# Scan input, gate input and projected rows kept in PSUM, and the two accumulated sums joined on PE

**Profiler page.** The page is one execution under the profiler, slowest core; times in us unless marked ns, Lnnn a source line. Parts: engine busy times, 40 slices in busy tenths (PEclk is TensorE's granted clock), DMA queues, the critical chain, the costliest instruction groups (busy, mean ns, idle before and its releaser), DMA issues.

```text
span 2436.7 us, 37719 instructions
## 1 busy us (share of the span) xinstructions
PE 1929.3 (79%) x11592; PEld 1091.3 (45%) x11592; DVE 1805.7 (74%) x4542; ACT 1611.8 (66%) x3141; POOL 1595.7 (65%) x1169
## 2 busy tenths in 40 slices
PE   2777788888897889888898979888888889765543
PEld 1333445454544545454544445454545445443331
DVE  2369797979788897969787896979797888765100
ACT  2445586777777786767777676868777786656321
POOL 0000166867777786868677786868687777777874
PEclk8988999999999999989999999989899999865555
DMA  3240526474656556474746565474746465445344
GB/s 118 76 120 22 135 57 139 94 159 105 138 116 151 115 138 140 97 181 91 159 101 135 108 148 127 106 172 92 174 98 144 104 157 117 102 71 115 62 87 83
DMA packets 353524, 283.38 MB, mean 116 GB/s; under 512 B 48064, under 2 KB 323248, under 8 KB 351024
## 3 DMA queue, kind: packets, MB, share of 16 engines
q1 hardware_dynamic: 251952, 200.69, 28.7%
q0 software_dynamic: 101376, 80.29, 22.9%
HBM read 121.46 MB, written 119.28 MB: 99 GB/s over the span
## 4 chain that ended last, share of the span: by engine, by line
PE 32%; DVE 27%; ACT 18%; issue 10%; POOL 6%; DMA 4%; SPq 2%; POOLq 0%; DVEq 0%; ACTq 0%
PE psum L1593 9%; PE psum L1618 7%; DVE hots L1462 5%; POOL acc_dram L1053 5%; DVE DH L1347 3%; DMA acc_dram<-Y,IDA 3%; DVE XS L1378 3%; ACT L1085 2%; PE psum L1820 2%; DVE hots L1526 2%; DVE XS L1380 2%; ACT hots L1189 2%; ACT XS L1145 2%; PE psum L1627 2%; PE psum L1761 1%
## 5 line engine op out<-in xcount | busy, mean ns | idle before, releaser
L1053 POOL DMA_INDIRECT acc_dram<-Y,IDA x512 | 833.2, 1627 | 206.4 <-issue 190.1
L1033 POOL DMA_INDIRECT G<-rows_dram,IDX x512 | 583.1, 1139 | 522.1 <-issue 420.7
L1462 DVE TENSOR_SCALAR_CACHE_REDUCE hots<-A,cand 96x384 f32<-96x384 f32 x720 | 400.7, 604 | 14.6 <-ACT A L1178 10.3
L1593 PE MATMUL psum<-SQ,m_all 128*128 128x384 f32 x576 | 230.1, 524 | 36.8 <-ACT SQ L1095 28.1
L1593 PE MATMUL psum<-U,m_all 128*128 128x384 f32 x576 | 234.6, 540 | 11.9 <-DVE DH L1329 6.1
L1575 DVE TENSOR_TENSOR Y<-psum,GT 128x256 f32<-128x256 f32 x256 | 108.1, 422 | 178.4 <-PE psum L1820 160.6
L1811 PE MATMUL psum<-PH,w1s 128*128 128x288 f32 x512 | 197.6, 470 | 33.9 <-DVE hots L1529 16.7
L1095 ACT ACTIVATE SQ<-psum 128x768 f32<-128x768 f32 x144 | 115.7, 803 | 121.3 <-PE psum L1593 102.7
L1618 PE MATMUL psum<-stack,wconv 96*32 96x384 f32 x1536 | 173.4, 588 | 18.7 <-DMA stack<-XS 18.7
L1200 ACT ACTIVATE PH<-psum 128x256 f32<-128x256 f32 x256 | 97.1, 379 | 135.4 <-PE psum L1805 132.8
L1820 PE MATMUL psum<-w2s,PH 128*128 128x128 f32 x1024 | 173.1, 296 | 0.0
(11 more groups left out here) (204 smaller groups left out, 4561.8 us busy)
## 6 DMA issues: line engine op xcount, KB each, us to landing
stack<-XS SPq DMA_DIRECT2D x384, 100.0 KB
rows_dram<-XT SPq DMA_DIRECT2D x16, 1296.0 KB
X<-in_x SPq DMA_DIRECT2D x16, 1152.0 KB, 6.6
acc_dram<-zero_dram SPq DMA_DIRECT2D x16, 1152.0 KB
acc_dram<-XT SPq DMA_DIRECT2D x16, 1152.0 KB
FT<-acc_dram SPq DMA_DIRECT2D x96, 192.0 KB, 3.3
FB<-acc_dram SPq DMA_DIRECT2D x96, 192.0 KB, 4.0
out<-OT SPq DMA_DIRECT2D x96, 192.0 KB
```

The lines of the kernel that those rows point to most:

```text
L1033: nc.gpsimd.indirect_dma_start(G[e % NG][:, c, :], None, rows_dram[of], bass.IndirectOffsetOnAxis(IDX[of][:, col:col + 1], 0)).then_inc(ga ...
L1053: nc.gpsimd.indirect_dma_start(acc_dram[to], bass.IndirectOffsetOnAxis(IDA[of][:, col:col + 1], 0), Y[e % NY][:, c, :], None, compute_op=A ...
L1462: last = v.tensor_scalar((GT1, EQ1, P1)[i], A[:], cand[:, i + 1:i + 2].bitcast(F32), 0.0, ALU.is_ge, ALU.add, accum_out=cnt[:, i:i + 1])
L1593: last = mm(psum[:, 2 * ps + a, 0:CH], weights, src[:, at + a * CH:at + (a + 1) * CH], start=True, stop=True)
```

**Starting point.**

| | before |
| --- | --- |
| time, median of 3 runs | 2440.52 us (2426.18 to 2444.47) |
| profiled execution, its own time | 2438.46 us |
| its span | 2436.7 us |
| busy: PE / DVE / ACT / POOL | 1929.3 / 1805.7 / 1611.8 / 1595.7 us |
| chain that ended last, by engine | PE 32%, DVE 27%, ACT 18%, issue 10%, POOL 6%, DMA 4% |
| busy from 1080 to 1217 us, one step of 137 us | PE 118.45, DVE 112.24, ACT 100.42, POOL 101.35 us |
| busy from 1255 to 1272 us | PE 16.06, DVE 16.72, ACT 12.63, POOL 14.56 us |
| mean granted clock of PE | 0.886 of full speed |

**Computes.**

```python
u = to_seq(silu(conv(xin)), k)                       # four directions k, 32 channels each
dt, Bm, Cm = split(einsum('bdl,rd->brl', u, Wx))
delta = softplus(einsum('brl,dr->bdl', dt, Wdt) + dtb)
dA = exp(delta * A)
dBu = (delta * u) * Bm
h = scan(dA, dBu)                                    # h[l] = dA[l] * h[l-1] + dBu[l]
y = h * Cm + Dp * u
y = layernorm(y, nw, nb) * silu(z)                   # the gate
xm = layernorm(concat(y @ Wout) * skip_scale * xh * se) @ proj_w + proj_b
x = x + xm
...
gating, index = top_k(softmax(layernorm(t) @ gate_weight), 288)
out = t.at[index].add(gating * (gelu(t_ln[index] @ w1 + b1) @ w2 + b2))
```

**Modification.**

`du` multiplies the B row in PSUM by U, in place, and `dbu` multiplies that by DH, in place; so `spread_b` comes ahead of `du`. `scan` reads its input from PSUM, in two instructions of 384 columns, the second of which takes its start from the first. `spread_c` writes the bank that the scan reads, so it waits for the scan. `yn` and `pr` write PSUM in place, and `g` and `x2` read them there. `join` is gone: `flip` multiplies FT and FB each by the identity and sums both in PSUM. In the list of calls `spread_b` and `decay` follow `delta`, `dbu` follows `du`, `spread_c` follows `scan`, and `g` follows `yn` for the second and third third. The diff without the removed names:

```diff
     def fetch(n):
         if fin:
             eng.fetch(s, n, k_flip[n - 2])
-
-    def join(n):
-        if fin:
-            eng.join(s, n)
...
     q.count(s, 4, ka)
     m.delta(s, 0)
+    m.spread_b(s, 0)
+    m.decay(s, 0)
     total(4)
...
     m.z(s, par, 2, 0)
     m.du(s, 0)
+    m.dbu(s, 0)
     total(5)
...
     turn_mixed(1)
     turned_mixed(1)
-    m.spread_b(s, 0)
     m.clamp(s, 2)
...
     decide(7)
     m.delta(s, 1)
+    m.spread_b(s, 1)
+    m.decay(s, 1)
     q.count(s, 8, ka)
...
     turn(4)
     gather(7)
-    m.dbu(s, 0)
-    m.decay(s, 0)
     layer1(2)
...
     layer1(4)
     blend(0)
-    m.spread_b(s, 1)
     q.ahead(s, 8)
...
     gelu(0, 2)
     m.du(s, 1)
+    m.dbu(s, 1)
     layer2(4)
     m.scan(s, 0)
+    m.spread_c(s, 0)
     q.count(s, 9, ka)
     summed(0)
     scatter_mixed(0)
-    m.spread_c(s, 0)
     weigh(4)
     m.delta(s, 2)
+    m.spread_b(s, 2)
+    m.decay(s, 2)
     total(9)
     layer2(5)
-    m.spread_b(s, 2)
     fetch(0)
...
     turned(5)
     scale_mixed(1)
-    m.dbu(s, 1)
-    m.spread_c(s, 1)
     layer2(6)
...
     m.yc(s, 0)
     m.du(s, 2)
+    m.dbu(s, 2)
     q.normalise(s, 0)
...
     q.ahead(s, 10)
     decide(10)
-    m.dbu(s, 2)
-    m.decay(s, 1)
-    m.decay(s, 2)
     m.scan(s, 1)
+    m.spread_c(s, 1)
     raw(1)
...
     q.count(s, 11, ka)
     turn(6)
-    m.spread_c(s, 2)
     scatter(4)
...
     turned(7)
     m.scan(s, 2)
+    m.spread_c(s, 2)
     layer1(6)
...
     layer1(7)
     before(7)
-    join(0)
     flip(0)
...
     q.ahead(s, 13)
     decide(13)
-    join(1)
     flip(1)
...
     m.var2(s, 2)
     m.yn(s, 1)
+    m.g(s, 1)
     rest(2)
...
     q.ranks(s)
     turn(10)
-    m.g(s, 1)
     q.places(s)
...
     turned(10)
     m.yn(s, 2)
+    m.g(s, 2)
     f.var1(nxt, 0)
...
     f.cen1(nxt, other, 1)
     f.sq1(nxt, 1)
-    m.g(s, 2)
     kh0 = q.bank7()
...
     f.xn(nxt, other, 0)
     f.cen1(nxt, other, 2)
-    join(3)
     flip(3)
...
     layer1(10)
     before(10)
-    join(2)
     flip(2)
...
     scatter(15)
     m.x2(s, par, 0)
-    join(4)
     flip(4)
...
     before(15)
     put(4)
-    join(5)
     flip(5)
...
             def du(self, s, t):
+                dve.wait_ge(S["bc_pe"], done(s, t))
+                v.tensor_tensor(slot(psum, t), slot(psum, t), halves(U[:, third(t)]), ALU.mult).then_inc(S["du"], 1)
+
+            def dbu(self, s, t):
                 dve.wait_ge(S["delta"], done(s, t))
-                v.tensor_tensor(DU[:, third(t)], DH[:, third(t)], U[:, third(t)], ALU.mult).then_inc(S["du"], 1)
-
-            def dbu(self, s, t):
-                dve.wait_ge(S["bc_pe"], done(s, t))
                 dve.wait_ge(S["du"], done(s, t))
-                v.tensor_tensor(halves(DU[:, third(t)]), halves(DU[:, third(t)]), slot(psum, t),
-                                ALU.mult).then_inc(S["dbu"], 1)
+                v.tensor_tensor(slot(psum, t), slot(psum, t), halves(DH[:, third(t)]), ALU.mult).then_inc(S["dbu"], 1)
             def scan(self, s, t):
                 dve.wait_ge(S["decay"], done(s, t))
                 dve.wait_ge(S["dbu"], done(s, t))
-                if t:
-                    wait(dve, S["h"], done(s, t - 1))
-                v.tensor_tensor_scan(DH[:, third(t)], CL[:, third(t)], DU[:, third(t)],
-                                     DH[:, t * TL - 1:t * TL] if t else 0.0, ALU.mult, ALU.add).then_inc(S["h"], 1)
+                for a in range(2):
+                    at = t * TL + a * CH
+                    if at:
+                        wait(dve, S["h"], both(s, t) - 2 + a)
+                    v.tensor_tensor_scan(DH[:, at:at + CH], CL[:, at:at + CH], psum[:, 2 * t + a, 0:CH],
+                                         DH[:, at - 1:at] if at else 0.0, ALU.mult, ALU.add).then_inc(S["h"], 1)
             def hc(self, s, t):
                 dve.wait_ge(S["cc_pe"], done(s, t))
-                dve.wait_ge(S["h"], done(s, t))
+                dve.wait_ge(S["h"], both(s, t))
                 v.tensor_tensor(halves(DU[:, third(t)]), halves(DH[:, third(t)]), slot(psum, t),
...
             def yn(self, s, t):
                 dve.wait_ge(S["rstd2"], done(s, t))
-                v.scalar_tensor_tensor(halves(CL[:, third(t)]), slot(psum, NORM2[t]), V["onorm_w"], halves(RS[t % 2][:]),
+                v.scalar_tensor_tensor(slot(psum, NORM2[t]), slot(psum, NORM2[t]), V["onorm_w"], halves(RS[t % 2][:]),
                                        ALU.mult, ALU.mult).then_inc(S["yn"], 1)
...
             def g(self, s, t):
                 dve.wait_ge(S["yn"], done(s, t))
                 dve.wait_ge(S["zs"], done(s, t))
-                v.scalar_tensor_tensor(CL[:, third(t)], CL[:, third(t)], V["onorm_b"], ZS[:, third(t)],
+                v.scalar_tensor_tensor(halves(CL[:, third(t)]), slot(psum, NORM2[t]), V["onorm_b"], halves(ZS[:, third(t)]),
                                        ALU.add, ALU.mult).then_inc(S["g"], 1)
...
             def pr(self, s, t):
                 dve.wait_ge(S["proj_pe"], done(s, t))
                 dve.wait_ge(S["rstd3"], done(s, t))
-                v.tensor_tensor(halves(CL[:, third(t)]), slot(psum, TAIL[t]), halves(RS[t % 2][:]), ALU.mult).then_inc(S["pr"], 1)
+                v.tensor_tensor(slot(psum, TAIL[t]), slot(psum, TAIL[t]), halves(RS[t % 2][:]), ALU.mult).then_inc(S["pr"], 1)
             def x2(self, s, par, t):
                 dve.wait_ge(S["pr"], done(s, t))
-                v.scalar_tensor_tensor(X[par][:, third(t)], CL[:, third(t)], proj_c, X[par][:, third(t)],
+                v.scalar_tensor_tensor(halves(X[par][:, third(t)]), slot(psum, TAIL[t]), proj_c, halves(X[par][:, third(t)]),
                                        ALU.add, ALU.add).then_inc(S["x2"], 1)
...
                                 ALU.mult).then_inc(S["bank6_clear"], 1)
-            def join(self, s, n):
-
-                wait(dve, fetched[n % 2], (s - 3) * 96 + (n // 2 + 1) * 32)
-                v.tensor_tensor(FT[n % 2][:], FT[n % 2][:], FB[n % 2][:], ALU.add).then_inc(S["joined"], 1)
-
         image_steps(Vector())
...
             def spread_c(self, s, t):
-                pe.wait_ge(S["dbu"], done(s, t))
+                pe.wait_ge(S["h"], both(s, t))
                 full(t, M["WCC"], U, t * TL).then_inc(S["cc_pe"], 1)
...
             def yc(self, s, t):
...
                 pe.wait_ge(S["u"], done(s, t))
                 if t == 2:
-                    pe.wait_ge(S["yn"], done(s, 0))
+                    pe.wait_ge(S["g"], done(s, 0))
                 for a in range(2):
...
             def cen1(self, b, par, t):
                 if t == 0:
                     wait(pe, x_loaded[par], (b + (2 - par)) * 8)
-                    wait(pe, S["yn"], b * TH - 1)
+                    wait(pe, S["g"], b * TH - 1)
                 elif t == 1:
...
             def var1(self, b, t):
                 pe.wait_ge(S["sq1"], done(b, t))
                 if t == 0:
-                    wait(pe, S["yn"], b * TH)
+                    wait(pe, S["g"], b * TH)
                 else:
...
                     wait(pe, *((S["ln2"], done(s)) if last_image else (S["xn"], both(s + 1, 1))))
                 elif t == 1:
-                    wait(pe, *((S["yn"], done(s)) if last_image else (S["ln1"], done(s + 1))))
+                    wait(pe, *((S["g"], done(s)) if last_image else (S["ln1"], done(s + 1))))
                 else:
-                    wait(pe, *((S["yn"], done(s)) if last_image else (S["xn"], both(s + 1))))
+                    wait(pe, *((S["g"], done(s)) if last_image else (S["xn"], both(s + 1))))
                 seq = CL[:].rearrange("p (h w) -> p h w", w=WW)
...
             def flip(self, s, n, k):
                 wait(pe, S["bank6_clear"], k - 1)
-                wait(pe, S["joined"], (s - 3) * FU + n + 1)
+                wait(pe, fetched[n % 2], (s - 3) * 96 + (n // 2 + 1) * 32)
                 for c in range(3):
-                    last = nc.tensor.transpose(bank6[:, c * 128:c * 128 + 128], FT[n % 2][:, c, :], M["IDENT"])
+                    tile = bank6[:, c * 128:c * 128 + 128]
+                    mm(tile, FT[n % 2][:, c, :], M["IDENT"], start=True, stop=False)
+                    last = mm(tile, FB[n % 2][:, c, :], M["IDENT"], start=False, stop=True)
                 last.then_inc(S["bank6_pe"], 1)
```

More of the change, by code:

```diff
@@ L163 @@
     gather = turn_mixed = turned_mixed = turn = turned = layer1 = before = gelu = layer2 = weigh = scatter = nothing
-    fetch = join = flip = flipped = put = clear = nothing
+    fetch = flip = flipped = put = clear = nothing
 IDLE = Program()
@@ L889, in whole @@
              "bank6_pe bank6_clear bank7_pe bank7_clear "
-             "matched at_match scaled spare pool_turn sp_turn acc_stored cleared joined rows_stored slots_stored slots_loaded").split()
+             "matched at_match scaled spare pool_turn sp_turn acc_stored cleared rows_stored slots_stored slots_loaded").split()
     S = {n: ctx.enter_context(nc.semaphore("m_" + n)) for n in names}
```

**After the run.** Run time went up by 7.2%.

The changed kernel takes 2614.73 us (median of 4 runs, 2601.96 to 2616.93) against 2442.49 us of before on the same chip: 1.0718 times the time, interval 1.065 to 1.0786. That is 172 us slower, where 30 us were forecast.

What follows compares the result with a forecast made beforehand. PE and VectorE were taken to bound the kernel together. Per step +0.8 (scans), +2.6, +2.0, +1.2 (flips), less about 3 (joins) and slack, gave about +2 us, +30 us over 15 steps: 2470 us, range 2425 to 2510.

Steps and rivals of the forecast that it cites:

- B spread: On PE, ahead of two of the search's totals: 1.3 to 1.56 us after delta, VectorE idle about 1.3 us twice a step.
- C spread: On PE, waiting for the scan with PE's queue behind it: after the third scan, layer 1 and flip about 2 us later.
- a decision waits for nothing after delta: In the search before the change: the decision had no wait once the delta pass was done.
- Split scans: On VectorE, each scan as two of 384 columns with a wait between: +0.2 to +0.3 us each, 0.8 us a step.
- Joins and flips: Six VectorE joins a step removed, about 3 us; six float32 matmuls replace three transposes on PE, +0.8 us a flip.
- a flip is roughly level on the path: On the path, the added PE matmuls replace a join of 0.54 us: roughly level, +0.2 us a flip, +1.2 a step.
- Whatever slack absorbs: In the sum per step, an unsized deduction for added waits hidden by slack, leaving about +2 us a step.
- The way to the other side: VectorE alone sets the step, new waits fall into existing ones, 40 us of work vanishes: 2405 us; over 1% faster 0.18.

**Why the prediction was wrong.**

**The main cause.** The kernel is slower by 172 us (2614.73 against 2442.49 us) because moved calls make three in-order queues wait on one another in the stretch that holds the scans. With only the calls moved (the B spread and decay behind delta, dbu behind du, the C spread behind the scan) and every instruction in its old form, the kernel took 1.0658 times the time of before; the whole change took 1.0718. VectorE's wait for PE ahead of the search's decisions was 70.6 us before, 173.7 us with only the calls moved and 211.2 us in the changed kernel. Some 1.5 per cent are left to the new forms and how they act with the moves, and were not run apart.

**The step that failed: the largest term of the moves was not in the sum.** The prediction counted two terms for them, 2.6 us a step for a B spread ahead of two totals and 2 us for the C spread. It did not count `decay`, which moved as well, in ScalarE's list. With `decay` alone moved the kernel took 2516.78 us, 84 us more than before, or 5.6 us a step over 15 steps. In two of its three new places ScalarE had just used another table: 46 table loads more, of 1.283 us each, counting those of the silu that then had to reload. At the third third it also stood idle for `delta` (35.8 us in all in that run, 56.7 us in the changed kernel; none before). The copies that PE needs for the experts stood behind it, the search's total stood behind those on PE, and VectorE behind the total. The Trainium skill, page "ScalarE: Activation LUTs", section "What ACT_TABLE_LOAD costs", puts a load at about 1283 ns for every set; the trace agrees to the nanosecond.

**B spread: the size came out near, the count did not.** The prediction had a B spread go ahead of two totals a step, at 1.3 us each. By the lists it goes ahead of three: those of decisions 4, 8 and 9. Against the kernel with `decay` alone moved, the one that moves the B spread and dbu too is slower by 1.7, 1.5 and 1.7 us in the intervals that end with these three decisions (3 to 4, 7 to 8, 8 to 9; mean of ten steps), and faster by 1.6 us from 4 to 5. The moves of the B spread, decay and dbu together cost 121 us (2553.85 against 2433.03 us). Less the 84 us of decay alone, some 37 us are left: 2.5 us a step over 15 steps, near the 2.6 forecast. That is a difference of two runs and not a run of its own, and since the third wait is offset by what is gained from 4 to 5, the near hit is in part luck. The reading that a decision waits for nothing after delta held for decision 9; decision 8 waited 0.38 us.

**In the changed kernel** the waits ahead of decisions 8 and 9 are longer than 1.3 us: 3.90 and 2.54 us in the step read. Ahead of the first, PE waited 1.10 us for delta, and then the spread took 2.09 us and layer 1 1.17 us at the low clock. The second total stood behind a B spread that waited for its delta and also ran at the low clock.

**A term that no line of the prediction had: the granted clock.** From decision 7 to 9 the clock was 1.00 (2.4 GHz) before in each of ten steps, and 0.69 or 0.79 after, as part of each stretch ran at 1.2 GHz. PE waited 1.10 us for delta and 1.64 us for ScalarE in it, and the four records of a spread then took 2.09 us in place of 1.46, and layer 1 1.17 in place of 0.65. The Trainium skill, page "TensorE: Matmul & The Clock Gate", section "HAM oscillation — how this bites in real kernels", tells of a kernel that falls back to the low clock at each wait for a transfer between its bursts of matmuls; the trace agrees in that the low clock comes back in every step, with waits for VectorE and ScalarE in place of a transfer. But not every wait is followed by it. With decay alone moved, waits on PE of 1.97 and 1.25 us in one stretch left the clock at 1.00. So what lowers it in this stretch stays open.

**How much is clock and how much is wait** was not isolated by a run, but the traces give bounds. With decay alone moved, half the steps ran from decision 7 to 9 at 1.00 and still took 12.4 to 12.5 us in place of 9.9 to 10.2; the others, at 0.86 or 0.87, took 12.6 to 12.8. In the changed kernel 5.7 of the 12 us that a step loses from decision 3 to 11 are in intervals at 1.00. In the rest, from decision 7 to 9, PE's mean busy time rose from 8.20 to 12.04 us for the same calls, so an estimate of the clock's share there is up to 3.8 us of the 6.4 us lost.

**C spread: right in kind, too small and at another scan.** The prediction had 2 us a step, behind the third scan. With it alone moved the kernel took 2465.82 against 2421.43 us, 44 us or 3 us a step, with 2.8 us of it between decisions 10 and 11. PE stood waiting behind the second scan (1.31 us in the step read, with layer 1 behind it). Behind the third it did not wait for the scan.

**Split scans, right in work.** Forecast +0.2 to +0.3 us each; the busy time rose from 85.9 to 96.0 us over 48 thirds, 0.21 us each. What it costs in time was not run apart.

**Joins and flips, near by counting the joins twice.** The sum has +0.2 us for each of six flips, and that is already 0.8 us of flip less 0.54 us of join; then it takes off about 3 us a step for the joins again. That makes 1.8 us a step less, or 27 us over 15 steps. With only the join and flip changed the kernel was 23 us faster (0.9904 times the time). So the number came near, but the reasoning that a flip is roughly level on the path was wrong: it gained.

**"Whatever slack absorbs" was too much.** The terms of 6.6 us a step, less 3 us of joins, were cut from 3.6 to 2 us for slack. VectorE worked 16.72 of 17 us in the scan stretch before, so there was next to none of it there. The step grew from 132.4 to 136.6 us to 144.4 to 145.7 us, about 10 us in the mean of ten.

**The way to the other side** (VectorE's work sets the step) does not hold: its busy time fell from 1805.7 to 1790.2 us and the time rose by 172 us.

**What to carry to other kernels.**

When a change moves calls in a list that several in-order engines share, price each moved call on each engine that takes it: what it waits for, what stands behind it there, and for ScalarE which table was in use. Here one call of 0.93 us (`decay`), made three times a step and moved ahead in the list, cost 84 us over the run. Where the data flow forces such a move, as PSUM in place did with the B row, its waits are part of its price, and putting the calls back alone trades part of them for others: the changed kernel with the B spread, decay and dbu at their old places was still 4.8 per cent slower than before, in place of 7.2.

**What the runs showed of the hardware that was not expected.**

With the joins gone from VectorE, and three transposes a flip on PE replaced by twice as many ordinary float32 matmuls, PE's granted clock was higher. With only that changed, the stretch from the last decision of a step to the first of the next ran at 0.96 to 0.98, where it had 0.89 to 0.95 before. PE had about 36 more records there and was busy 65.1 to 66.8 us against 63.6 to 67.7 us, and the stretch took 75.0 to 76.6 us in place of 75.3 to 79.1. Whether the clock rose for the kind of matmul, for their number or for the shorter waits is not shown, as no run changed one of them alone. Two of these stretches of before (length, then busy of PE, PE's weight loads, DVE, ACT, POOL; then the granted clock of PE, the DMA share, GB/s):

```profile
1149.90:1229.00 79.10, 67.71 (x427) 40.08 (x429) 59.95 (x110) 55.33 (x108) 55.02 (x41) 0.89 0.68 156
1286.50:1365.50 79.00, 67.61 (x427) 39.98 (x429) 59.90 (x110) 55.27 (x108) 54.84 (x41) 0.89 0.69 156
```

and two of the kernel with only the join and flip changed:

```profile
1134.30:1210.90 76.60, 66.74 (x462) 42.25 (x464) 58.10 (x106) 56.41 (x110) 54.34 (x42) 0.96 0.73 165
1266.50:1341.50 75.00, 65.14 (x462) 41.10 (x465) 58.27 (x106) 56.55 (x110) 55.35 (x43) 0.98 0.71 160
```

How much of the 23 us is this clock and how much the joins' 51.8 us off VectorE was not run apart. The higher clock is in the changed kernel too: its mean clock is 0.901 against 0.886, while the 16 us from decision 7 to 9, which lost the most, are at 0.69 to 0.79. A mean clock over the span did not show the stretch that lost the time.
